# Two attention layers and two expert layers on one core: k's stack filled by one transfer that ScalarE issues, q's three issued by SyncE

## The chip, the cores and the metric

The kernel runs on one core of one Trainium2 chip. The metric is the device time of one execution in microseconds (us). The engines are called PE (TensorE matmul), PEld (TensorE weight load), DVE (VectorE), ACT (ScalarE), POOL (GpSimd) and SP (SyncE). SP computes nothing here: it issues transfers in the order of its program and waits on semaphores between them. A name with q behind it (SPq, ACTq) is the sequencer of that engine, where waits, register operations and the issue of transfers run.

## The reference

Sixteen batches of 256 rows of 128 features pass through four layers. Each adds the layer norm of its result to its input:

```
x = x + ln(attn0(ln(x)));  x = x + ln(experts8(ln(x)));  x = x + ln(attn1(ln(x)));  x = x + ln(experts2_and_shared(ln(x)))

attention: q, k, v = split(x @ W);  16 heads of 8 dims
           scores = q @ k.T / sqrt(8);  (attn1: keys after the query are masked)
           out = softmax(scores) @ v     (attn0: then @ W_o + b_o)
```

The first expert layer sends each row to one of eight experts, the second to one of two beside a shared one.

## The kernel before, in words

**The stacks.** A head has only 8 dims, and q and k are fp32. Each is split into three bf16 parts (high, middle, low), and the product q·k is made as one bf16 matmul over 72 rows: 3 parts of q times 3 parts of k times 8 dims. `q_stack` and `k_stack` hold these 72 rows for all 16 heads and 256 positions, one row being 4096 bf16 values, 8 KB. Every part stands three times in its stack, so that each part of q meets each part of k. Rows 72 to 74 of `q_stack` hold the parts of the negated row maximum (the *shift*), and rows 72 to 74 of `k_stack` are ones: the transposed scores come out of the matmul with the maximum already subtracted.

**How a batch gets its stacks.** PE projects q and k, ACT copies them out (lines 949 to 966), POOL splits off the lower parts (lines 787 to 791, semaphore `split_lo`), SP writes k's and q's parts to DRAM (the *bounces*, lines 635 and 636, 128 partitions each) and reads them back: three transfers of 24 rows for k (line 645), three of 24 rows for q (line 648). Each adds 16 to the semaphore `stacked`. The first score matmul of a batch waits for all six (line 1563, `QK_DMAS = 6`), and so does the next batch's bounce (line 634).

**The shift.** When DVE has all row maxima of a batch (line 1173), POOL splits them, PE transposes them (line 1531), ACT copies them to `mT` (line 944, `max_out`), and SP writes them to rows 72 to 74 of `q_stack` (line 625, `shift`: 48 pieces of 512 bytes). The first transposed-score matmul of that batch waits for it (line 1583).

**The order of work.** Each engine has its own program over *passes*. In a pass, five batches stand at different steps: one is projected and stacked, one has its maxima found, one gets its shift (`fold_max`), one is attended. A pass has 16 slots in the first attention and 12 in the second (the causal one); a slot is one group of transposed scores (line 1590), one group of scores (line 1570) and one exponential on ACT (line 983, into `stage`). Engines run their programs in order, so a wait holds up all that stands behind it on that engine. Of 18 passes with a shift or a stack in each attention, 14 have both. While no batch is attended yet (the first passes of an attention), the pipeline fills.

In SP's program of such a pass, the shift stands between the bounces and the six stack transfers. In ACT's program `max_out` stands in slot 11 of the first attention and slot 9 of the second.

Of the kernel before, what the change touches and what calls it, by code (L numbers as in the profile page):

```python
# [13 lines left out]
BATCHES, SEQ = 16, 256  # L14
TPB = SEQ // P
TILES = BATCHES * TPB
HEADS = 16
HD = D // HEADS
# [7 lines left out]
PARTS = 3  # L26
STACK = PARTS * PARTS * HD
SHIFT = STACK
RING = 4
# [178 lines left out]
def after(eng, sem, count):  # L208

    if not isinstance(count, int) or count > 0:  # L210
        eng.wait_ge(sem, count)


def settled(eng, count):

    return count if isinstance(count, int) else eng.to_reg(count)
# [61 lines left out]
def sandwich_kernel(nc, x_in, w_qkv0, w_o, b_o, r_w, r_b, fw1, fb1, fw2, fb2, w_qkv1, b_qkv1,  # L278
                    gate_w, ew1, eb1, ew2, eb2, sw1, sb1, sw2, sb2, out):
    with ExitStack() as ctx:  # L280
# [47 lines left out]
        q_stack = sb("q_stack", [P, RING, HEADS, SEQ], BF16)  # L328
        k_stack = sb("k_stack", [P, RING, HEADS, SEQ], BF16)
        v = sb("v", [P, RING, TPB, HEADS, VW])  # L330
# [164 lines left out]
        FIRST_LOOPED = 5  # L495

        SORT_PARTS = 4
        QK_DMAS = 2 * PARTS
        N_WEIGHTS_1, N_WEIGHTS_F, N_WEIGHTS_R = 6, 11, 4 + 2 * EXPERTS
        x_rows = x_in.rearrange("b (t p) d -> p (b t) d", p=P)  # L500
        out_rows = out.rearrange("b (t p) d -> p (b t) d", p=P)
# [78 lines left out]
        def _(sp):  # L580
# [40 lines left out]
            def attention(a):  # L621
                def shift(b):

                    sp.wait_ge(sig.mT_sb, b.n + 1)
                    sp.dma_start(q_stack[SHIFT:SHIFT + PARTS, b.ring, :, :], mT[0:PARTS * HEADS, :]).then_inc(sig.shifted, 16)

                def stack(b, fold_max):

                    split = settled(sp, b.n + 1)
                    landed = settled(sp, 16 * QK_DMAS * b.n)  # L630
                    bounced = settled(sp, 16 * (b.n + 1))
                    used = settled(sp, a.through(b, -1) - RING * a.slots + a.slots)
                    sp.wait_ge(sig.split_lo, split)
                    after(sp, sig.stacked, landed)
                    sp.dma_start(qk_dram[b.ring, 1].rearrange("c i h t -> (i h) c t"), qk_parts[:, b.pair, 1]).then_inc(sig.k_bounced, 16)
                    sp.dma_start(qk_dram[b.ring, 0].rearrange("c i h t -> (i h) c t"), qk_parts[:, b.pair, 0]).then_inc(sig.q_bounced, 16)
                    if fold_max:
                        shift(fold_max)
                    sp.wait_ge(sig.k_bounced, bounced)
                    after(sp, sig.st_ps, used)  # L640
                    parts = qk_dram[b.ring].rearrange("s c i h t -> s c i (h t)")
                    every = [HD, PARTS, HEADS * SEQ]
                    blocks = [slice(part * PARTS * HD, (part + 1) * PARTS * HD) for part in range(PARTS)]
                    for rows in blocks:
                        sp.dma_start(k_stack[rows, b.ring, :, :], parts[1].rearrange("c i n -> i c n")).then_inc(sig.stacked, 16)
                    sp.wait_ge(sig.q_bounced, bounced)
                    for part, rows in enumerate(blocks):
                        sp.dma_start(q_stack[rows, b.ring, :, :], parts[0, part].unsqueeze(1).to_broadcast(every))\
                            .then_inc(sig.stacked, 16)

                def iteration(prepare, project, find_max, fold_max, attend, finish, i=None, result=None):
                    if i == BATCHES - 2 and not a.causal:
                        for k in range(2):
                            store(k)
                    if project:
                        stack(project, fold_max)
                        if isinstance(project.n, int) and project.n in (1, 2, 3):
                            load_x(project.n)
                        if i == 1 and not a.causal:
                            load_router()  # L660
                        if i is None and not a.causal:
                            load_expert(project.n - FIRST_LOOPED)
                    elif fold_max:
                        shift(fold_max)
                run_attention(sp, a, iteration)
# [273 lines left out]
        def _(act):  # L939
            def attention(a, before=lambda i: None):  # L940
# [27 lines left out]
                def v_out(b):  # L968
                    act.wait_ge(sig.v_ps, b.n + 1)
                    if isinstance(b.n, int) and b.n == 0:  # L970
                        act.wait_ge(v_ones, 1)
                    after(act, sig.pv_done, PVS * (b.n - RING + 1))
                    act.activation(v[:, b.ring, :, :, 0:HD], ps_shared[a.shared["v"]][:, 0:TPB * D].rearrange("p (t h d) -> p t h d", t=TPB, h=HEADS),
                                   ACT.Copy).then_inc(sig.v_sb, 1)

                def exp(b, u):

                    m, j, heads = a.units_T[u]
                    act.wait_ge(sig.st_ps, a.through(b, u))
                    if u == 0 or m != a.units_T[u - 1][0]:  # L980
                        after(act, sig.pv_done, PVS * b.n + m - RING + 1)
                    q0 = P if a.causal and m % TPB else 0
                    act.activation(probs[:, m % RING, j:j + heads, q0:SEQ],  # L983
                                   ps_st[:, a.bank(b, u, T_BANKS), 0:heads * (SEQ - q0)].rearrange("p (h q) -> p h q", h=heads),
                                   ACT.Exp, scale=SCALE).then_inc(sig.probs, 1)
# [11 lines left out]
                def iteration(prepare, project, find_max, fold_max, attend, finish, i=None, result=None):  # L997
                    for slot in range(a.slots):
                        if slot == 2 and finish:
                            o_out(finish, 1)  # L1000
                        if slot == a.pv_slot[PVS // 2 - 1] + 1 and attend:
                            o_out(attend, 0)
                        if attend:
                            exp(attend, slot)
                        if slot == a.at["xn"] and project:
                            xnT_out(project)
                        if slot == a.at.get("on") and finish:
                            onT_out(finish)
                        if slot == a.at["qk"] and project:
                            qk_out(project)  # L1010
                        if slot == a.at["qk"] + 1 and project:
                            split_hi(project)
                        if slot == a.at["max"] and fold_max:
                            max_out(fold_max)
                        if slot == a.at["v"] and project and not a.causal:
                            v_out(project)
                        if (i, slot) in ROUTE_XT and not a.causal:
                            route_xT(ROUTE_XT[i, slot])
                run_attention(act, a, iteration, before)
# [814 lines left out]
```

## Time and profile before

| what | value |
|---|---|
| median of 3 runs | 941.4 us (940.72 to 945.4) |
| profiled execution, its own time | 943.76 us |
| its span, first to last instruction | 942.0 us |
| PE busy | 858.2 us, 91% |
| DVE, ACT, POOL busy | 57%, 50%, 48% |
| mean granted clock of PE | 0.959 of full speed |
| DMA queue q1 (all that SP issues) | 68291 packets, 89.95 MB, 30.8% of 16 engines |

The span is that of one profiled execution; its own time lies 1.76 us above the span, and 2.4 us above the median of the runs. Busy shares are averages over four layers with different limits. The first attention lasts from about 10 to 315 us, the first expert layer to about 460, the second attention to about 750, the last layer to the end.

### The profile page before, as it was taken

The page shows a single profiled execution, that of the slowest core. Times are in us where ns is not written, and L with a number is a line of the kernel's source. Part 1 is how long each engine was busy: PE and PEld are TensorE (multiplying, and loading weights), DVE is VectorE, ACT ScalarE, POOL GpSimd, SP SyncE. Part 2 cuts the span into 40 slices and gives each one's busy share as a digit, 9 for nine tenths or more (in the row PEclk, how much of TensorE's full clock was granted, in tenths as well). Part 3 has the DMA queues.
Part 4 walks back from the last instruction along what each step waited for, and adds up shares of the span by engine and source line. Part 5 has one row for each costly group of instructions (what it writes and reads, how often), then busy time and mean ns, then how long its engine had stood idle before and what let it go on. Part 6 is the DMA issues. An engine that isn't in the chain of part 4 may idle for free.

```text
span 942.0 us, 22163 instructions
## 1 busy us (share of the span) xinstructions
PE 858.2 (91%) x7299; PEld 595.5 (63%) x7299; DVE 536.7 (57%) x1590; ACT 474.1 (50%) x959; POOL 449.5 (48%) x650
## 2 busy tenths in 40 slices
PE   6799999999988879888879999999999899999995
PEld 3366656666646438777446667667676577777774
DVE  2778778787887363333246776877676513333221
ACT  2176767777756204333113666666665644444442
POOL 5334455555433317777345455665552524444440
PEclk9589999999999889999987999999999999999998
DMA  3454454544312027777643333333331000000000
GB/s 104 128 148 120 134 140 111 146 119 127 97 55 70 11 108 252 289 288 255 175 127 97 112 96 108 99 101 103 102 105 54 3 1 12 12 11 11 11 12 22
DMA packets 70858, 95.97 MB, mean 102 GB/s; under 512 B 8067, under 2 KB 58531, under 8 KB 66179
## 3 DMA queue, kind: packets, MB, share of 16 engines
q1 hardware_dynamic: 68291, 89.95, 30.8%
q0 software_dynamic: 2496, 5.12, 2.0%
q8 instruction: 40, 0.66, 0.3%
q14 instruction: 31, 0.25, 0.1%
HBM read 51.74 MB, written 19.33 MB: 75 GB/s over the span
## 4 chain that ended last, share of the span: by engine, by line
PE 57%; DMA 11%; DVE 11%; issue 8%; POOL 7%; SPq 2%; ACT 2%; DVEq 0%; POOLq 0%; ACTq 0%
PE banks L1605 8%; PE banks L1791 8%; PE banks L1782 8%; PE banks L1570 8%; PE banks L1590 7%; DMA q_stack<-qk_dram 5%; DVE nmax L1173 4%; DMA q_stack<-mT 4%; PE banks L1547 3%; PE banks L1587 3%; POOL routed_y L860 3%; PE banks L1497 2%; POOL work L853 2%; PE banks L1567 2%; PE banks L1615 2%
## 5 line engine op out<-in xcount | busy, mean ns | idle before, releaser
L1173 DVE TENSOR_REDUCE nmax<-banks 128x2 f32<-128x512 f32 (+1 forms) x448 | 298.9, 686 | 131.1 <-PE banks L1570 126.9
L983 ACT ACTIVATE stage<-banks 128x512 f32<-128x512 f32 x448 | 260.3, 600 | 125.2 <-PE banks L1590 121.5
L1570 PE MATMUL banks<-k_stack,q_stack 72*128 72x256 bf16 (+1 forms) x1024 | 181.6, 271 | 18.3 <-DMA q_stack<-qk_dram 10.7
L1590 PE MATMUL banks<-q_stack,k_stack 75*128 75x256 bf16 (+1 forms) x1024 | 172.8, 262 | 4.2 <-DMA q_stack<-mT 2.3
L1570 PEld LDWEIGHTS banks<-k_stack,q_stack 72*128 72x128 bf16 x1024 | 91.7, 101 | 59.2 <-DVE nmax L1173 26.6
L1605 PE MATMUL banks<-stage,v 128*32 128x256 f32 (+1 forms) x2048 | 124.3, 360 | 1.4 <-ACT stage L983 1.4
L1791 PEld LDWEIGHTS banks<-late 128*128 128x128 f32 x768 | 98.9, 192 | 38.2 <-issue 38.2
L1590 PEld LDWEIGHTS banks<-q_stack,k_stack 75*128 75x128 bf16 x1024 | 89.5, 98 | 49.4 <-issue 23.6
L1080 ACT ACTIVATE late<-banks,late 128x512 f32<-128x512 f32 x96 | 66.0, 687 | 83.6 <-PE banks L1782 83.6
L787 POOL TENSOR_TENSOR work<-work 128x512 f32<-128x512 f32 x32 | 37.1, 1158 | 139.6 <-ACT work L966 139.6
L1791 PE MATMUL banks<-late 128*128 128x128 f32 x768 | 99.8, 275 | 0.0
L1782 PE MATMUL banks<-late 128*128 128x512 f32 x192 | 96.5, 598 | 0.0
L1605 PEld LDWEIGHTS banks<-stage,v 128*32 128x32 f32 x2048 | 53.6, 109 | 47.6 <-issue 15.6
L1567 PE MATMUL banks<-mask_q,ident_bf 128*128 128x256 bf16 (+1 forms) x192 | 62.1, 324 | 9.5 <-DVE nmax L1173 6.7
L1587 PE MATMUL banks<-mask_k,ident_bf 128*128 128x256 bf16 (+1 forms) x192 | 60.5, 315 | 2.9 <-DMA q_stack<-mT 1.5
L990 ACT ACTIVATE work<-banks 128x512 f32<-128x512 f32 x64 | 38.3, 598 | 49.4 <-PE banks L1605 49.3
L1497 PE MATMUL banks<-ones_bf 128*128 128x512 bf16 x225 | 57.6, 420 | 2.6 <-POOL ids_i L728 2.2
L1436 DVE TENSOR_TENSOR late<-banks,late 128x512 f32<-128x512 f32 x8 | 5.5, 692 | 90.1 <-PE banks L1791 90.1
L1383 DVE TENSOR_SCALAR work<-banks,late 128x128 f32<-128x128 f32 x78 | 23.8, 348 | 53.9 <-PE banks L1705 53.1
L853 POOL DMA_INDIRECT work<-routed_x,token x39 | 37.9, 972 | 33.6 <-DVE owner L1373 22.1
L904 POOL TENSOR_TENSOR late<-late,neg_half 128x4 f32<-128x4 f32 x8 | 8.1, 1017 | 87.6 <-DVE late L1446 87.6
L813 POOL TENSOR_TENSOR post_rstd<-post_ve,neg_half 128x2 f32<-128x2 f32 x32 | 22.6, 707 | 54.6 <-DVE post_nmean L1221 54.6
(200 smaller groups left out, 1302.6 us busy)
## 6 DMA issues: line engine op xcount, KB each, us to landing
late<-late SPq DMA_DIRECT2D x39, 578.0 KB
k_stack<-qk_dram SPq DMA_DIRECT2D x96, 192.0 KB
q_stack<-qk_dram SPq DMA_DIRECT2D x96, 192.0 KB
qk_dram<-work SPq DMA_DIRECT2D x64, 192.0 KB, 2.3
late<-L_ffn_W SPq DMA_DIRECT2D x16, 256.0 KB, 6.2
late<-routed_y SPq DMA_DIRECT2D x8, 256.0 KB, 4.8
out<-x SPq DMA_DIRECT2D x7, 256.0 KB, 2.3
x<-L_attn_x SPq DMA_DIRECT2D x3, 512.0 KB, 8.1
```

What stands on the lines that cost most here:

```text
L853: pool.indirect_dma_start(s_x[:, ring, :], None, routed_x, bass.IndirectOffsetOnAxis(token[:, s:s + 1], 0))\
L983: act.activation(probs[:, m % RING, j:j + heads, q0:SEQ], ps_st[:, a.bank(b, u, T_BANKS), 0:heads * (SEQ - q0)].rearrange("p (h q) -> p h ...
L1080: act.activation(f_h[:, u % 4, :], hidden_bank(u), ACT.Relu, bias=mb1[:, u // FC, u % FC:u % FC + 1])\
L1173: dve.tensor_reduce(nmax[:, b.pair, qt, h:h + heads], ps_s[:, a.bank(b, u, S_BANKS), :].rearrange("p (h k) -> p h k", h=heads), AX.X, ALU.max,
L1497: pe.matmul(banks[:, 3, :].rearrange("p (n d) -> p n d", d=P), ones_bf[:], wide_ones, start=True, stop=True)
L1567: pe.matmul(bank[:, :, keys - P:keys], ident_bf[:], mask_q[:].unsqueeze(1).to_broadcast([P, heads, P]), start=True, stop=False, skip_group ...
L1570: last = pe.matmul(bank[:, h, :], q_stack[0:STACK, b.ring, h0 + h, qt * P:(qt + 1) * P], k_stack[0:STACK, b.ring, h0 + h, 0:keys], start=n ...
L1587: pe.matmul(bank[:, :, 0:P], ident_bf[:], mask_k[:].unsqueeze(1).to_broadcast([P, heads, P]), start=True, stop=False, skip_group_check=True)
L1590: last = pe.matmul(bank[:, h, :], k_stack[0:SHIFT + PARTS, b.ring, h0 + h, kt * P:(kt + 1) * P], q_stack[0:SHIFT + PARTS, b.ring, h0 + h, ...
L1605: last = pe.matmul(ps_o[VW * j:VW * (j + 1), quarter % 2, q0:SEQ], v[:, b.ring, kt, quarter * HPQ + j, :], probs[:, m % RING, j, q0:SEQ], ...
L1782: pe.matmul(hidden_bank(u), mw1[:, m, c * P:(c + 1) * P], f_xT[:, pair, m, :], start=True, stop=True)\
L1791: last = pe.matmul(y_bank(pair)[:, t, :], f_h[:, u % 4, t * P:(t + 1) * P], mw2[:, m, c, :], start=u == 0 and t == 0, stop=u == UNITS - 1, ...
```

## The change

k's stack is filled by one transfer over all 72 rows instead of three over 24, and ACT issues it, in `stack_k`, one slot after `max_out` (`a.at["v"] + 4`: slot 12 in the first attention, slot 10 in the second). SP issues q's three transfers alone, after waiting for q's bounce, and no longer waits for k's. The roles of the rows change with it: k's parts now stand each three times in a row (a source that repeats), q's three parts are read as a group for each dim, three times. The products that are summed stay the same. `stacked` counts four transfers for a batch instead of six.

```diff
-        QK_DMAS = 2 * PARTS
+        QK_DMAS = 1 + PARTS
...
-                    sp.wait_ge(sig.k_bounced, bounced)
                     after(sp, sig.st_ps, used)
...
-                    every = [HD, PARTS, HEADS * SEQ]
                     blocks = [slice(part * PARTS * HD, (part + 1) * PARTS * HD) for part in range(PARTS)]
+                    sp.wait_ge(sig.q_bounced, bounced)
                     for rows in blocks:
-                        sp.dma_start(k_stack[rows, b.ring, :, :], parts[1].rearrange("c i n -> i c n")).then_inc(sig.stacked, 16)
-                    sp.wait_ge(sig.q_bounced, bounced)
-                    for part, rows in enumerate(blocks):
-                        sp.dma_start(q_stack[rows, b.ring, :, :], parts[0, part].unsqueeze(1).to_broadcast(every))\
-                            .then_inc(sig.stacked, 16)
+                        sp.dma_start(q_stack[rows, b.ring, :, :], parts[0].rearrange("c i n -> i c n")).then_inc(sig.stacked, 16)
...
+                def stack_k(b):
+
+                    bounced = settled(act, 16 * (b.n + 1))
+                    used = settled(act, a.through(b, -1) - RING * a.slots + a.slots)
+                    act.wait_ge(sig.k_bounced, bounced)
+                    after(act, sig.st_ps, used)
+                    act.dma_start(k_stack[0:STACK, b.ring, :, :], qk_dram[b.ring, 1].rearrange("c i h t -> (c i) (h t)").unsqueeze(1)
+                                  .to_broadcast([PARTS * HD, PARTS, HEADS * SEQ])).then_inc(sig.stacked, 16)
...
+                        if slot == a.at["v"] + 4 and project:
+                            stack_k(project)
```

On SP, in a looped pass of the first attention, these rows stood before (a row is a line of the kernel, an operation, what it writes and reads, its shape, and the semaphores that it waits for; `work` holds q's and k's parts):

```order
L635 DMA qk_dram<-work 128x3x256 [waits a_stacked,a_split_lo]
L636 DMA qk_dram<-work 128x3x256
L624 REGISTER_ALU
L625 DMA q_stack<-mT 3x16x256 [waits a_mT_sb]
L645 DMA k_stack<-qk_dram 24x1x4096 [waits a_st_ps,a_k_bounced]
L645 DMA k_stack<-qk_dram 24x1x4096 x2
L648 DMA q_stack<-qk_dram 24x1x4096 [waits a_q_bounced]
L648 DMA q_stack<-qk_dram 24x1x4096 x2
```

At the same place in SP's program of the changed kernel stand these:

```order
L635 DMA qk_dram<-work 128x3x256 [waits a_stacked,a_split_lo]
L636 DMA qk_dram<-work 128x3x256
L624 REGISTER_ALU
L625 DMA q_stack<-mT 3x16x256 [waits a_mT_sb]
L644 DMA q_stack<-qk_dram 24x1x4096 [waits a_q_bounced,a_st_ps]
L644 DMA q_stack<-qk_dram 24x1x4096 x2
```

The three transfers of k are gone from behind the shift, and q's three follow it directly.

On ACT, slots 11 to 13 of the same pass read so before (`stage<-banks` is the exponential of a slot, `mT<-banks` the copy that the shift waits for):

```order
L944 ACTIVATE mT<-banks 64x256 [waits a_shifted]
L979 REGISTER_ALU
L211 REGISTER_ALU [waits a_st_ps]
L983 ACTIVATE stage<-banks 128x512 [waits a_pv_done]
L979 REGISTER_ALU
L983 ACTIVATE stage<-banks 128x512 [waits a_st_ps]
```

And so in the changed kernel:

```order
L939 ACTIVATE mT<-banks 64x256 [waits a_shifted]
L983 REGISTER_ALU
L211 REGISTER_ALU [waits a_st_ps]
L987 ACTIVATE stage<-banks 128x512 [waits a_pv_done]
L216 ISA
L977 DMA k_stack<-qk_dram 72x1x4096 [waits a_st_ps,a_k_bounced]
L983 REGISTER_ALU
L987 ACTIVATE stage<-banks 128x512 [waits a_st_ps]
```

One exponential stands between the copy that releases the shift on SP and the new transfer on ACT. In the second attention the order is the same, one exponential between the two.

## Rows read from the trace of the kernel before

**Rows 1.** The page: the chain that ended last, shares of the span by engine.
```profile
PE 57%; DMA 11%; DVE 11%; issue 8%; POOL 7%; SPq 2%; ACT 2%; DVEq 0%; POOLq 0%; ACTq 0%
```

**Rows 2.** Who waited for q_stack, whole span: us in total, times.
```profile
  PE banks L1570: 10.7, 5
...
  PE banks L1567: 2.8, 2
  PE banks L1590: 2.3, 9
  PE banks L1587: 1.5, 3
```

**Rows 3.** The chain, first attention filling: start us, us, what.
```profile
17.14 0.73 SPq L645
...
20.68 6.59 DMA q_stack<-qk_dram
...
27.31 0.62 PE banks L1570 x2
```

**Rows 4.** DMA activity, 225.6 to 234 us: packets while one batch's stacks land.
```profile
DMA packets 192, 1.18 MB, mean 140 GB/s; under 512 B 48, under 2 KB 48, under 8 KB 48
```

**Rows 5.** Busy time in two stretches (last: clock, DMA share, GB/s): stacks, then bounces.
```profile
225.60:233.90 8.30, 7.93 (x76) 4.85 (x75) 5.99 (x14) 6.28 (x14) 4.51 (x7) 1.00 0.45 142
219.95:221.45 1.50, 1.50 (x22) 0.68 (x22) 1.47 (x6) 0.43 (x2) 1.13 (x4) 1.00 0.93 262
```

**Rows 6.** SP's timeline of a looped pass, first attention: start us, us, line, operation.
```profile
219.06 0.38 SPq L635 DMA_DIRECT2D qk_dram<-work  x1
...
223.29 0.80 SPq L625 DMA_DIRECT2D q_stack<-mT  x1
224.19 2.06 SPq L645 DMA_DIRECT2D k_stack<-qk_dram  x3
226.30 2.01 SPq L648 DMA_DIRECT2D q_stack<-qk_dram  x3
```

**Rows 7.** ACT's timeline of the same pass (last: idle time before it, and releaser).
```profile
222.89 0.38 ACT L944 ACTIVATE mT<-banks 64x256 bf16<-64x256 f32 x1
223.15 1.27 ACT L983 ACTIVATE stage<-banks 128x512 f32<-128x512 f32 x2
225.37 1.08 ACT L983 ACTIVATE stage<-banks 128x512 f32<-128x512 f32 x2 [0.95 <-PE banks L1590]
```

**Rows 8.** DMA activity, 223.2 to 226.2 us, in 40 slices of 75 ns.
```profile
DMA  0000000000000000090001122210000099000500
```

**Rows 9.** PE's timeline behind that shift.
```profile
226.19 0.39 PE L1590 MATMUL banks<-q_stack,k_stack 75*128 75x256 bf16 x2 [0.19 <-DMA q_stack<-mT]
```

**Rows 10.** The second attention, chain, 580 to 585 us.
```profile
580.33 0.04 ACTq L979
...
580.66 0.37 ACT mT L944
...
581.05 2.77 DMA q_stack<-mT
...
583.95 0.28 PE banks L1587
```

**Rows 11.** The second attention, ACT's timeline.
```profile
580.17 0.60 ACT L983 ACTIVATE stage<-banks 128x512 f32<-128x512 f32 x1 [0.18 <-PE banks L1590]
...
581.20 0.60 ACT L983 ACTIVATE stage<-banks 128x512 f32<-128x512 f32 x1 [0.17 <-PE banks L1590]
583.41 0.60 ACT L983 ACTIVATE stage<-banks 128x512 f32<-128x512 f32 x1 [1.62 <-PE banks L1590]
```

**Rows 12.** DMA activity, 236.6 to 239.1 us, in 40 slices of 62.5 ns: GB/s, then queues.
```profile
GB/s 262 533 279 254 287 287 270 262 270 222 123 33 0 0 0 0 0 0 0 0 0 0 0 0 0 0 0 8 8 8 8 8 8 16 8 8 8 25 16 25
...
q8 instruction: 1, 0.02, 4.1%
```

## The prediction, made before the changed kernel ran

> **What bounds the kernel now.** I read the chain of work that ended last first. TensorE holds 57% of it and transfers 11% [rows 1]: the two attentions are paced by PE, and what a stack transfer can be worth is the time in which PE stands still for one. The list of who waited for `q_stack` has that time. Scores (lines 1570 and 1567) waited 10.7 and 2.8 us for the stacks, in 7 places; transposed scores (lines 1590 and 1587) waited 2.3 and 1.5 us for the shift, in 12 places [rows 2]. So the stacks cost PE little, mostly while an attention fills, and the shift stands at PE's door in many passes, each time by a few tenths of a us.
>
> In the first fill the chain is bare: SP issues k's first transfer at 17.14, q's last ends its issue at 20.68, the landing takes 6.59 us more, and PE starts at 27.31 [rows 3].
>
> In a looped pass I read SP, ACT, the transfers and PE side by side. SP issues the bounces from 219.06, the shift at 223.29, k's three at 224.19, q's three at 226.30 [rows 6]. The shift is issued as soon as ACT's copy (222.89, 0.38 us) is done [rows 7]. Its data move about 1.4 us after the issue: in the 75 ns slices from 223.2 the run of small digits, slices 20 to 26, is the shift (224.70 to 225.25), and the two nines at 225.60 are the first rows of k's stack [rows 8]. PE, which had nothing else to do, starts the transposed scores at 226.19 after 0.19 us idle for the shift [rows 9]. In the second attention the same chain runs from `mT` at 580.66 through the shift's 2.77 us to PE at 583.95 [rows 10].
>
> **The change, part by part.**
>
> *What it saves.* A batch's stacks are 144 rows of 8 KB [rows 4]. In the 8.30 us in which they move, the 16 transfer engines are busy 0.45 of the time, that is 7.2 engines' worth; the bounces, over 128 partitions, keep 0.93 of 16 busy [rows 5]. So a 24-row transfer runs on about 8 engines, 18 rows on each, at 0.45 x 16 x 8.3 / 144 = 0.415 us a row. How far the 72-row transfer spreads no row shows. Between 8 engines (9 rows each, nothing saved) and 16 (4.5 rows) I take 12: 6 rows on an engine beside q's 9, so 15 in place of 18, and the stacks land 3 x 0.415 = 1.2 us sooner (bounds 0 and 1.9). SP also saves k's three issues, 2.06 us [rows 6], but the fill shows that engines and not the issue set the landing: 18 rows at 0.415 are 7.5 us, from a first row at about 18.6 to 26. The gain counts only where PE waits: 1.2 us at each of the two fills and up to 1.2 at the five other waits of [rows 2], together 7 x 1.2 = 8.4 at most; several of these waits are shorter than 1.2 us or have another engine close behind, so I take 6 us (bounds 0 and 12, the latter with 16 engines and nothing behind).
>
> The Trainium skill ("DMA: Bandwidth & Descriptors", section "Why a DMA increments its semaphore by 16 and not by 1") lets a transfer use the largest number of engines up to 16 that divides the slowest dimension of both sides; today's 24 rows with 8 dims give 8, as the row's 7.2 bears out, and 72 with 24 would give 12. Its section "Issuing engines are not separate DMA queues" says that transfers issued from several engines share the same 16 and save only issue time; by that alone the gain would be that of the spread, as in the sum.
>
> *What it costs on ACT.* 32 issues. A SyncE issue of 24 rows takes 2.06 / 3 = 0.69 us [rows 6]; ACT's may take 0.4 (the bounce's) to 0.8 (the shift's). The sequencer goes on while the engine computes: at 580.33 it ran a register operation inside an exponential that lasted from 580.17 to 580.77 [rows 10, 11]. The exponential behind the transfer in slot 13 is thus at most some 0.6 us late, and the next one had 0.95 us to spare [rows 7]; in the second attention 1.62 us [rows 11]. Nothing on the path; without that cover it would be 32 x 0.7 = 22 us. ACT's wait for k's bounce is over by then: the bounces had moved by 221.45 [rows 5], and slot 12's place comes at 223.2.
>
> *What it moves.* Here lies the forecast. Before, k's rows stood on SP's queue behind the shift and could not touch it. Now ACT issues them right behind the exponential that starts at 223.15, so at about 223.2 if the sequencer runs ahead and at 223.75 if it waits for the exponential; the shift is issued at 223.29 [rows 6, 7]. In the second attention the exponential starts at 581.20 and the shift is issued at 581.05 [rows 10, 11]. With the same 1.4 us to first data, k's 8 KB rows reach the transfer engines within -0.1 to +0.8 us of the shift's 512-byte pieces. That large and small pieces from two queues get in each other's way the trace shows once: an instruction fetch of 16 KB on queue q8, busy 4.1% of 16 engines in 2.5 us = 1.64 us, began in a run of bounce pieces; 15 engines were done by 237.35, and the last pieces, of one engine, moved only from 238.3 on, at 8 GB/s [rows 12]. The small ones stood still until the large one was through.
>
> The shift's pieces use about three engines (no slice of [rows 8] shows more than 2 tenths), 16 each; k puts 4.5 to 9 rows on each of its engines. The shift can be late by nothing (its pieces are through first) up to 6 x 0.415 = 2.5 us (all of k's rows get ahead; 3.7 with 9). I take three rows, 1.2 us, as the two start nearly together and neither end is nearer. PE already idles for the shift by 0.19 us [rows 9], so nearly all of it is felt; I count 0.3 us as given back by PE's other waits in the pass, an estimate, and 0.9 us stays. Behind PE's wait stand all scores, thus DVE's maxima and ACT's exponentials of the pass. It happens in the 14 passes of each attention that have both a shift and a stack: 28 x 0.9 = 25 us.
>
> *Sum.* -6 + 0 + 25 = +19 us. The profiled execution takes 943.8, so 963; the median lies 2.4 lower: **960 us**.
>
> **The rivals.**
>
> *The shift stays clear* (faster). If ACT issues some 0.5 us after SP, the shift's 0.55 us of data are through first. For it: in the second attention the shift leads by 0.15 us already, and an ACT that waits for its exponential adds 0.6. Against it: in the first attention that wait still leaves an overlap. Only the gain is left: 943.8 - 6 - 2.4 = 935 us. It decides at a shift less than about 0.5 us late on average, where 28 x (0.5 - 0.3) = 6 us eats the gain.
>
> *The shift passes only after all of k's rows.* Then 2.5 us late, 2.2 felt: 28 x 2.2 = 62, and 941.4 + 62 - 6 = 997 us. A strict turn by turn of 16 small pieces with 6 large ones gives this. The Trainium skill ("DMA: Bandwidth & Descriptors", section "Queues, rings and completion order") describes such turns, packet by packet between the queue rows. For it: the piece that held up the bounces was never set aside [rows 12]; against it: that was one large piece, not six in a row.
>
> *Half and half.* The collision costs about 0.5 us a pass, or comes in one attention only and costs little: -6 + 6 = 0, 941 us.
>
> *The spread fails*, k's 72 rows run on 8 engines: no gain, and the collision lasts longer; it lies between the second rival and the forecast.
>
> **How the numbers follow.** Forecast (950 to 978) 0.36; shift clear 0.31; half and half 0.14; all rows ahead, the failed spread among it, 0.19. The range for 8 in 10 takes in the clear case and nearly all of the last: 932 to 1000; if the shift is hit, 948 to 1000. This measurement tells 0.5%, 4.7 us, from no change. Faster 0.31, within 0.5% 0.14, slower 0.55.
>
> **What the profile after would show.** The stacks of the first fill land about 1 us sooner and PE's wait there shrinks from 10.2 us between k's first issue and PE's start to about 9. From `mT` on ACT to the shift's landing it is 3.2 us now [rows 10]; I expect over 4, in most passes, as the main thing that PE waits for in the two attentions, with passes about 0.9 us longer. A second DMA queue appears. ACT's busy time stays; a gap of some 0.5 us shows behind the slot's exponential. I am wrong if the shift still lands 2.8 us after its issue, if ACT's exponentials wait for their own sequencer on the path, or if the stacks land no sooner.

## The result, and the profile after

| | before | after |
|---|---|---|
| median, same chip, 6 runs each | 944.99 us (940.72 to 947.38) | 1020.92 us (1005.02 to 1026.77) |
| ratio, 95% interval | 1 | 1.0713 (1.0657 to 1.0768) |
| profiled execution, its span | 942.0 us | 1021.7 us (its own time 1023.49) |
| PE busy | 858.2 us | 889.2 us |
| mean granted clock of PE | 0.959 | 0.917 |

The change costs 7.1%, and the time lies outside the predicted range of 932 to 1000 us. The ratio goes by the two fastest executions of the changed kernel (1005.02 and 1015.26 us), as the other four, the profiled one among them, were over 1.5% above the fastest; by the medians of all six the change costs 8.0%, and the profiled execution that is read below spans 79.7 us (8.5%) more than the one before.

**Where the time went.** The page of the changed kernel, from its parts on busy time (engine, us, share, instructions), queues (packets, MB, share of 16 engines) and the chain that ended last, which answers to [rows 1]:

```profile
PE 889.2 (87%) x7299; PEld 612.7 (60%) x7299; DVE 537.7 (53%) x1590; ACT 475.3 (47%) x959; POOL 449.8 (44%) x650
...
q10 hardware_dynamic: 2688, 18.88, 7.1%
...
PE 55%; DMA 17%; DVE 10%; POOL 7%; issue 7%; ACT 2%; SPq 0%; DVEq 0%; POOLq 0%; ACTq 0%
DMA q_stack<-mT 12%; PE banks L1611 9%; PE banks L1596 7%; PE banks L1797 7%; PE banks L1576 7%; PE banks L1788 7%; PE banks L1553 3%; DVE nmax L1179 3%; PE banks L1593 3%; POOL routed_y L855 2%; POOL work L848 2%; PE banks L1573 2%; DMA work<-routed_x,token 2%; PE banks L1621 2%; DMA q_stack<-qk_dram 1%
```

The share of transfers on the chain has gone from 11 to 17%, and one transfer alone, the shift (`q_stack<-mT`), holds 12% of the span. Who waited for `q_stack` after the change (us in total, times), the list that answers to [rows 2]:

```profile
  PE banks L1596: 55.5, 14
...
  PE banks L1593: 5.7, 5
...
  PE banks L1576: 5.3, 1
...
  PE banks L1573: 2.2, 2
```

Line 1596 is the former 1590 and line 1593 the former 1587 (transposed scores, which wait for the shift), 1576 and 1573 the former 1570 and 1567 (scores, which wait for the stacks). The waits for the stacks fell from 13.5 to 7.5 us, so 6.0 us were saved. The waits for the shift rose from 3.8 to 61.2 us: 57.4 us more. PE's busy time rose by 889.2 - 858.2 = 31.0 us for the same 7299 matmuls. Together 57.4 + 31.0 - 6.0 = 82.4 us, where the span grew by 79.7: these three terms are the whole growth of the profiled execution to within 3 us.

**One late pass.** SP's and ACT's timelines of a looped pass of the first attention (start us, us, engine, line, operation), which answer to [rows 6] and [rows 7]. First SP:

```profile
297.87 0.79 SPq L625 DMA_DIRECT2D q_stack<-mT  x1
298.76 2.05 SPq L644 DMA_DIRECT2D q_stack<-qk_dram  x3
```

Then ACT:

```profile
297.47 0.38 ACT L939 ACTIVATE mT<-banks 64x256 bf16<-64x256 f32 x1
297.59 0.76 ACTq L977 DMA_DIRECT2D k_stack<-qk_dram  x1
297.73 0.60 ACT L987 ACTIVATE stage<-banks 128x512 f32<-128x512 f32 x1
```

ACT's sequencer ran ahead of its engine and issued k at 297.59, before the exponential behind which the transfer stands in the program had begun, and while the copy to `mT` was still running. SP can issue the shift only once that copy is done, at 297.87. So k is 0.28 us ahead. The transfers' activity shows what that does, in two stretches that follow each other (packets of both queues and their sizes, then each queue's packets, MB and share). 299.0 to 302.3 us:

```profile
DMA packets 87, 0.64 MB, mean 194 GB/s; under 512 B 9, under 2 KB 9, under 8 KB 9
...
q10 hardware_dynamic: 81, 0.59, 65.6%
q1 hardware_dynamic: 6, 0.05, 5.8%
```

302.3 to 304.6 us:

```profile
DMA packets 96, 0.30 MB, mean 132 GB/s; under 512 B 14, under 2 KB 62, under 8 KB 62
...
q1 hardware_dynamic: 91, 0.29, 50.3%
```

In the first stretch 81 of the 84 packets of ACT's queue q10 moved, k's 72 rows of 8 KB among them, and not one packet between 512 bytes and 2 KB, the size of the shift's pieces ("under 512 B" and "under 2 KB" are both 9). In the second stretch that class has 62 - 14 = 48 packets: the whole shift. The two did not take turns. The chain has the landing:

```profile
297.87 6.61 DMA q_stack<-mT
```

That is 6.61 us from issue to landing; it was 2.77 [rows 10]. PE's timeline behind it, which answers to [rows 9]:

```profile
299.53 0.39 PE L1596 MATMUL banks<-q_stack,k_stack 75*128 75x256 bf16 x2
...
304.53 0.61 PE L1596 MATMUL banks<-q_stack,k_stack 75*128 75x256 bf16 x2 [3.95 <-DMA q_stack<-mT]
```

PE idles 3.95 us where it idled 0.19, and the same pair of matmuls then takes 0.61 us instead of 0.39. The busy times by stretch show the second cost (us, then PE, PEld, DVE, ACT, POOL with their instructions, then the granted clock, DMA share, GB/s):

```profile
296.50:300.60 4.10, 4.08 (x42) 2.58 (x40) 3.73 (x12) 3.07 (x8) 1.25 (x3) 1.00 0.31 92
300.60:304.53 3.93, 0.00 (x1) 0.01 (x1) 1.37 (x3) 0.44 (x1) 2.39 (x4) 0.74 0.59 144
304.53:310.00 5.47, 5.47 (x32) 3.21 (x33) 1.38 (x2) 2.58 (x5) 0.00 (x0) 0.56 0.17 52
310.00:313.00 3.00, 2.88 (x31) 2.03 (x33) 2.31 (x5) 2.64 (x6) 1.01 (x1) 1.00 0.00 0
```

The clock was at its upper level (2.4 GHz) until PE stood still for 3.93 us. In the 5.5 us that follow it is 0.56, nearly all at the lower level (1.2 GHz). Then it is back. Another whole pass, from one bounce to the next, 226.97 to 249.97 us, has the sum of both costs:

```profile
226.97:249.97 23.00, 17.76 (x156) 11.52 (x156) 13.16 (x34) 11.90 (x27) 8.38 (x14) 0.85 0.41 92
```

And before, at the same place:

```profile
219.06:234.97 15.91, 15.54 (x156) 10.22 (x156) 12.97 (x34) 11.80 (x27) 8.38 (x14) 1.00 0.34 104
```

The pass is 7.09 us longer. In it the shift, issued at 231.28, took 7.62 us to land, 4.85 more than 2.77, and the same 156 matmuls took 17.76 - 15.54 = 2.2 us more. That is 7.05 us.

**A pass that is not late.** In the second attention SP issues the shift at 661.73 (0.78 us), and ACT k behind it. ACT's timeline there, which answers to [rows 11]:

```profile
661.34 0.36 ACT L939 ACTIVATE mT<-banks 64x256 bf16<-64x256 f32 x1
661.88 0.60 ACT L987 ACTIVATE stage<-banks 128x512 f32<-128x512 f32 x1 [0.17 <-PE banks L1596]
662.04 0.77 ACTq L977 DMA_DIRECT2D k_stack<-qk_dram  x1
664.09 0.60 ACT L987 ACTIVATE stage<-banks 128x512 f32<-128x512 f32 x1 [1.62 <-PE banks L1596]
```

k is 0.31 us behind the shift here, and the chain shows the shift as it was, which answers to [rows 10]:

```profile
661.73 2.77 DMA q_stack<-mT
664.50 0.12 issue
664.62 0.28 PE banks L1593
```

The transfers from 662.9 to 663.6 us:

```profile
DMA packets 46, 0.02 MB, mean 33 GB/s; under 512 B 1, under 2 KB 46, under 8 KB 46
```

All 46 are small, and k's rows move only behind them. So 0.3 us decides which transfer moves first, and the first one moves whole. It is so in every pass by the start of each packet: in the 15 late ones at least 68 of k's 72 rows begin before the shift's first piece, in the 13 others all 48 pieces begin before k's first row. Over the whole trace k is issued 0.17 to 0.40 us ahead of the shift in all 14 passes of the first attention that have both and in the first such pass of the second; there the shift lands 5.9 to 7.6 us after its issue. In the other 13 passes of the second attention k comes 0.29 to 1.14 us behind, and the landing takes 2.7 to 2.8 us, as before.

**The first fill.** The chain of the changed kernel, which answers to [rows 3]:

```profile
17.20 0.74 SPq L644
...
18.68 7.12 DMA q_stack<-qk_dram
25.80 0.04 issue
25.84 0.62 PE banks L1576 x2
```

ACT issues k at 16.57 here, and PE starts 25.84 - 16.57 = 9.3 us later, where it was 10.2.

### The profile page after: what moved, and what is told of

It reads as the page before. It is cut to its first block, busy times and chain, and to the rows that moved or that the text cites. A ratio compares the mean times of both kernels' runs of the same rounds, so it can differ in the third digit from the quotient of the medians.

```text
span 1021.7 us, 22133 instructions
## 1 busy us (share of the span) xinstructions
PE 889.2 (87%) x7299; PEld 612.7 (60%) x7299; DVE 537.7 (53%) x1590; ACT 475.3 (47%) x959; POOL 449.8 (44%) x650
## 3 DMA queue, kind: packets, MB, share of 16 engines
q10 hardware_dynamic: 2688, 18.88, 7.1%
## 4 chain that ended last, share of the span: by engine, by line
PE 55%; DMA 17%; DVE 10%; POOL 7%; issue 7%; ACT 2%; SPq 0%; DVEq 0%; POOLq 0%; ACTq 0%
DMA q_stack<-mT 12%; PE banks L1611 9%; PE banks L1596 7%; PE banks L1797 7%; PE banks L1576 7%; PE banks L1788 7%; PE banks L1553 3%; DVE nmax L1179 3%; PE banks L1593 3%; POOL routed_y L855 2%; POOL work L848 2%; PE banks L1573 2%; DMA work<-routed_x,token 2%; PE banks L1621 2%; DMA q_stack<-qk_dram 1%
## 5 line engine op out<-in xcount | busy, mean ns | idle before, releaser
L1596 PE MATMUL banks<-q_stack,k_stack 75*128 75x256 bf16 (+1 forms) x1024 | 180.5, 271 | 55.5 <-DMA q_stack<-mT 55.5
L1576 PE MATMUL banks<-k_stack,q_stack 72*128 72x256 bf16 (+1 forms) x1024 | 186.7, 277 | 12.5 <-DVE nmax L1179 5.7
L1611 PE MATMUL banks<-stage,v 128*32 128x256 f32 (+1 forms) x2048 | 137.7, 391 | 1.4 <-ACT stage L987 1.4
L1576 PEld LDWEIGHTS banks<-k_stack,q_stack 72*128 72x128 bf16 x1024 | 95.8, 103 | 50.8 <-DVE nmax L1179 21.1
L1611 PEld LDWEIGHTS banks<-stage,v 128*32 128x32 f32 x2048 | 56.5, 115 | 54.9 <-issue 22.2
```

Of the source, the lines that this page charges most:

```text
L1576: last = pe.matmul(bank[:, h, :], q_stack[0:STACK, b.ring, h0 + h, qt * P:(qt + 1) * P], k_stack[0:STACK, b.ring, h0 + h, 0:keys], start=n ...
L1596: last = pe.matmul(bank[:, h, :], k_stack[0:SHIFT + PARTS, b.ring, h0 + h, kt * P:(kt + 1) * P], q_stack[0:SHIFT + PARTS, b.ring, h0 + h, ...
L1611: last = pe.matmul(ps_o[VW * j:VW * (j + 1), quarter % 2, q0:SEQ], v[:, b.ring, kt, quarter * HPQ + j, :], probs[:, m % RING, j, q0:SEQ], ...
```

## The experiments

Each result is the ratio to the kernel before on the same chip, with its 95% interval. The two columns of PE are of the profiled execution (of the changed kernel, the one at 1023.49 us). "Lead" is how long the shift is issued ahead of k; minus is behind. The first pass of an attention that has both transfers has no attended batch, and the table leaves its lead out where it lies outside the range given. There k came 0.3 to 0.4 us ahead of the shift after the change and with a third of k ahead (second attention), and with slots 14 and 13 (both attentions). With k ahead in the second attention its leads are 0.16 us in the first attention and -0.34 in the second. In the two kernels with k behind everywhere SP issues k in that pass, 0.8 to 0.9 us behind the shift.

| kernel | lead, first attention | lead, second | PE waits for the shift | PE busy | ratio |
|---|---|---|---|---|---|
| before | 0.8 to 0.9 | 0.9 | 3.8 us | 858.2 us | 1 |
| after | -0.17 to -0.40 | 0.29 to 1.14 | 61.2 | 889.2 | 1.0713 (1.0657, 1.0768) |
| k in slot 14 | 2.1 | 0.3 to 1.1 | 12.0 | 859.2 | 1.0067 (1.0032, 1.0102) |
| k in slot 13 | 0.54 to 0.92 | 0.3 to 1.1 | 11.9 | 851.4 | 0.9989 (0.9958, 1.0020) |
| a third of k ahead | -0.16 to -0.39 | 0.3 to 1.1 | 33.6 | 878.8 | 1.0476 (1.0430, 1.0522) |
| k ahead in the second attention | 2.1 | -0.47 to -0.59 | 48.6 | 883.7 | 1.0738 (1.0688, 1.0788) |
| one queue, k ahead | -0.8 | -0.8 | 105.9 | 918.0 | 1.1553 (1.1495, 1.1610) |
| one queue, k behind | 0.9 | 0.9 | 4.3 | 856.1 | 0.9957 (0.9932, 0.9982) |
| the same again | 0.9 | 0.9 | 3.7 | 857.5 | 0.9931 (0.9905, 0.9956) |
| the same, k in three | 0.9 | 0.9 | 3.8 | 859.1 | 1.0000 (0.9971, 1.0029) |
| ACT issues in fills only | (one queue) | (one queue) | 4.5 | 856.9 | 0.9942 (0.9908, 0.9976) |
| slot 14, behind everywhere | 2.1 | 0.3 to 1.1 | 3.5 | 858.8 | 0.9987 (0.9950, 1.0024) |
| slot 13, behind everywhere | 0.55 to 0.62 | 0.3 to 1.1 | 4.0 | 860.1 | 0.9930 (0.9897, 0.9962) |

The theory that these traces suggest: whichever of the two transfers is issued first moves whole, and a shift that comes second waits for all of k's rows (A in the first expectations). Its rivals: ACT's issue holds up its own engine (B); the new transfers themselves are slower (C); two queues slow each other whatever the order.

**k two slots later in the first attention.**

```diff
-                        if slot == a.at["v"] + 4 and project:
+                        if slot == a.at["v"] + (4 if a.causal else 6) and project:
```

> The changed kernel, with ACT's issue of k's transfer two slots later in the first attention (slot 14 instead of 12), so behind the shift's issue on SP. Theory A (first come, first served: k's rows, issued 0.2 us ahead of the shift, hold the shift's small pieces up until they are through): the shift lands within about 3 us of its issue in 13 of the 14 passes of the first attention, and only the two passes without an attended batch (one in each attention) stay late; time 0.99 to 1.01 of before. Theory B (ACT is held up by issuing, 0.77 us each): unchanged, 1.06 to 1.08. Theory C (the new transfers themselves are slower, 72 rows with a repeated source and q read as a group): unchanged, 1.06 to 1.08.

949.5 us (940.5 to 953.3). Two landings of the shift from its chain, in a pass that has no attended batch (where ACT has no exponentials to hold the transfer back) and in a looped one:

```profile
42.00 7.19 DMA q_stack<-mT
...
78.55 2.79 DMA q_stack<-mT
```

The 13 looped passes are clear. Only the first pass with both transfers in each attention stays late (k 0.40 and 0.32 us ahead, landings 7.19 and 6.42 us). A move by two slots on ACT removes nearly all of the 7%, with all 32 issues on ACT, the new transfers and the second queue still there; that refutes the first two rivals. The third is not tested here: k's first row moves some 1.5 us after its issue, and with a lead of 2.1 us the shift has landed by then. The next kernel tests it.

**k one slot later.**

```diff
-                        if slot == a.at["v"] + 4 and project:
+                        if slot == a.at["v"] + (4 if a.causal else 5) and project:
```

> ScalarE issues k one slot later in the first attention (slot 13), the second attention as in the changed kernel. Theory A (it is a matter of which is issued first, and a short lead of the shift is enough): k comes 0.5 to 1.5 us behind the shift, the shift lands 2.7 to 3.0 us after its issue in the looped passes, and the time is that of the kernel with slot 14, 943 to 952 us, or a little less as the stacks land sooner. Rival B (the two share the engines while both move, so that the lead must cover the shift's whole transfer): the shift lands 3.5 to 5 us after its issue in the 13 looped passes, 960 to 995 us.

942.45 us. ACT's timeline shows the new place of the transfer, behind the exponentials of two slots instead of inside the copy to `mT`:

```profile
189.40 0.38 ACT L939 ACTIVATE mT<-banks 64x256 bf16<-64x256 f32 x1
189.66 1.19 ACT L987 ACTIVATE stage<-banks 128x512 f32<-128x512 f32 x2
190.40 0.77 ACTq L977 DMA_DIRECT2D k_stack<-qk_dram  x1
```

The shift of this pass, issued at 189.80, has a lead of 0.60 us and lands after 2.89 us by the chain. A lead far shorter than the shift's own transfer is enough, and two queues do not slow the shift when it is issued first.

**Only a third of k ahead.** ACT issues 24 of the 72 rows in slot 12, and SP the other 48 behind the shift (`QK_DMAS = 2 + PARTS`).

```diff
-                    act.dma_start(k_stack[0:STACK, b.ring, :, :], qk_dram[b.ring, 1].rearrange("c i h t -> (c i) (h t)").unsqueeze(1)
-                                  .to_broadcast([PARTS * HD, PARTS, HEADS * SEQ])).then_inc(sig.stacked, 16)
+                    act.dma_start(k_stack[0:PARTS * HD, b.ring, :, :], qk_dram[b.ring, 1, 0].rearrange("i h t -> i (h t)").unsqueeze(1)
+                                  .to_broadcast([HD, PARTS, HEADS * SEQ])).then_inc(sig.stacked, 16)
```

> ACT issues only the first third of k's rows (24 of 72) in slot 12; SP issues the other 48 rows in one transfer behind the shift, then q's three. Theory A: the dose falls: 3 rows on each of 8 engines get ahead of the shift instead of 6 on 12, the shift lands 1.3 to 2.5 us later than before in the same 15 passes instead of 3 to 5, and the time is 1.02 to 1.04 of before. Theory B: ACT issues as often and nearly as long as in the changed kernel, so 1.06 to 1.07. Theory C says nothing sharp: 1.05 to 1.07.

987.0 us. The same 15 passes are late, but the shift lands after 4.2 to 5.7 us instead of 5.9 to 7.6, and PE's largest wait for it is 3.1 us instead of 5.1 (the list of PE's waits: us in total, times, longest):

```profile
PE banks L1599 <- DMA q_stack<-mT: 29.9, 14, 3.1
```

Fewer rows ahead, a shorter delay: 1.4 to 2.9 us above the 2.8 us of a clear shift, where all 72 rows cost 3.1 to 4.8. The ratio came out above what was expected, because the expectation left out the clock: PE's busy time rose by 20.6 us here.

**k ahead in the second attention, clear in the first.**

```diff
-                        if slot == a.at["v"] + 4 and project:
+                        if slot == (a.at["max"] if a.causal else a.at["v"] + 6) and project:
```

> The first attention as in the kernel with slot 14 (k well behind the shift), and in the second attention k is issued in the slot of the copy to mT, right behind that copy in ScalarE's program, so that it goes out as the copy starts and 0.2 to 0.5 us ahead of the shift. Theory A (order of issue): the second attention, clear until now, becomes the slow one: shift landings of 5.5 to 7.5 us in some 13 passes, each 3 to 5 us and its share of a lower granted clock longer: 949.5 + 13 x 5 = 1015 us (990 to 1045). Rival B (something of the first attention makes the shift late, such as its longer slots or its bounces; the second can bear k's transfer at any place): landings stay at 2.8 us and the time at 945 to 955 us.

1012.0 us, and the two attentions have changed places. ACT's timeline in the second:

```profile
604.79 0.77 ACTq L977 DMA_DIRECT2D k_stack<-qk_dram  x1
604.97 0.37 ACT L939 ACTIVATE mT<-banks 64x256 bf16<-64x256 f32 x1
```

The chain there:

```profile
605.36 6.91 DMA q_stack<-mT
612.27 0.12 issue
612.39 0.39 PE banks L1593
```

And PE's waits over the whole execution:

```profile
PE banks L1593 <- DMA q_stack<-mT: 46.0, 15, 4.4
...
PE banks L1596 <- DMA q_stack<-mT: 2.6, 9, 0.4
```

Nothing of the first attention is needed for the loss. The first attention of this kernel also narrows the point at which it turns: in its first pass with both transfers the shift is issued at 42.22 and k at 42.38, 0.16 us behind. The transfers from 43.6 to 44.13 us:

```profile
DMA packets 49, 0.02 MB, mean 45 GB/s; under 512 B 2, under 2 KB 49, under 8 KB 49
```

Of the shift's 48 pieces 47 move here, before the first row of 8 KB. In the changed kernel 0.17 us the other way (shift 104.26, k 104.09) gave a landing of 6.01 us.

**One queue, k ahead of the shift.** SP waits for the copy to `mT`, issues k's transfer, then the shift, then q's three; ACT issues nothing.

```diff
+                    after(sp, sig.st_ps, used)
+                    sp.wait_ge(sig.k_bounced, bounced)
+                    if fold_max:
+                        sp.wait_ge(sig.mT_sb, copied)
+                    sp.dma_start(k_stack[0:STACK, b.ring, :, :], ...).then_inc(sig.stacked, 16)
                     if fold_max:
                         shift(fold_max)
-                    after(sp, sig.st_ps, used)
...
-                        if slot == a.at["v"] + 4 and project:
-                            stack_k(project)
```

> SyncE issues everything: it waits for the copy to mT, then issues k's single transfer of 72 rows, then the shift, then q's three. One queue, no transfer on ScalarE, k ahead of the shift by one issue (about 0.7 us). Theory A (what counts is that k's rows stand ahead of the shift's pieces on the engines they share, whichever engine issues them): the shift lands 6 to 7 us after its issue, as in the changed kernel's first attention, and now in the passes of both attentions, some 28 of them, each with 0.7 us more of issue; first attention some 85 us longer as in the changed kernel, second some 60 to 90 us longer, 1060 to 1110 us in all. Rival B (it takes a second queue, or ScalarE as the issuer, to hold the shift up): the shift lands 2.8 us after its issue, the passes lose the 0.7 us of issue alone, 28 x 0.7 = 20 us, 955 to 965 us.

1091.1 us. Shifts land 5.0 to 6.6 us after their issue (6 to 7 were expected), now in both attentions:

```profile
PE banks L1591 <- DMA q_stack<-mT: 55.2, 14, 4.9
PE banks L1588 <- DMA q_stack<-mT: 50.7, 15, 4.8
```

It takes neither ACT nor a second queue: what costs is k's rows ahead of the shift. PE's busy time is 918.0 us here. In the four kernels with 14 or more late passes it rises with the waits, 20.6 us for 29.8 more of waiting, 25.5 for 44.8, 31.0 for 57.4, 59.8 for 102.1: half a us and more for each us that PE stands still. With two late passes nothing can be told (+1.0 us with slot 14, -6.8 with slot 13), as the kernels without a late shift already differ by 4 us (856.1 to 860.1).

**One queue, k behind the shift.** SP issues k's transfer between the shift and q's three; ACT issues none.

```diff
+                    sp.wait_ge(sig.k_bounced, bounced)
+                    sp.dma_start(k_stack[0:STACK, b.ring, :, :], ...).then_inc(sig.stacked, 16)
                     sp.wait_ge(sig.q_bounced, bounced)
```

> The new transfers (one of 72 rows for k, three of 24 for q), but all four issued by SP behind the shift, as the six were before. Theory A: no shift is late, time 0.985 to 1.00 of before, the gain coming from the wider spread of k's rows where PE waits for stacks. Theory B: the same, since ACT issues nothing. Theory C: the stacks land later than before and PE waits for them, 1.03 or more.

937.2 us, and 937.1 in a second set of runs beside the two kernels below:

> The one-queue kernel once more (SyncE issues k's single transfer behind the shift, then q's three), beside the two others on the same chip: 934 to 940 us, 0.4% below the kernel before. If it comes out at the time of before, the gain seen first was that chip's.

This keeps the single transfer and gives up ACT's issue, and it is 0.4 to 0.7% faster than before. The third kernel of that set splits k's transfer into three of 24 rows again:

```diff
+                    for part, rows in enumerate(blocks):
+                        sp.dma_start(k_stack[rows, b.ring, :, :], parts[1, part].unsqueeze(1).to_broadcast([HD, PARTS, HEADS * SEQ]))\
+                            .then_inc(sig.stacked, 16)
```

> One queue, everything behind the shift, k's stack in the changed kernel's arrangement (each part three times in a row), but filled by three transfers of 24 rows instead of one of 72. Theory A (what the one-queue kernel gains, 0.4%, comes from the spread of 72 rows over 12 engines and from two issues less): the gain goes, 940 to 944 us, and the passes with further loads are 17.2 to 17.7 us long again. Rival B (the gain comes from the roles of the rows, or is none): 935 to 939 us.

943.05 us: the gain is gone, so it belongs to the one transfer over 72 rows. The stretch in which the 144 rows of one batch move, first with one transfer (clock, DMA share and GB/s last):

```profile
220.82:228.05 7.23, 6.87 (x69) 4.13 (x66) 5.27 (x12) 5.88 (x13) 3.78 (x5) 1.00 0.58 163
```

Then with three:

```profile
223.44:231.14 7.70, 7.33 (x71) 4.30 (x69) 5.74 (x13) 6.00 (x13) 4.05 (x6) 1.00 0.46 153
```

The single transfer has 0.58 of the engines busy instead of 0.46, but a row then takes 0.58 x 16 x 7.23 / 144 = 0.466 us instead of 0.394, and the stacks of this batch are through only 0.47 us sooner. Such stretches differ from pass to pass (6.5 to 9.7 us); over the 28 passes of either trace that have a shift and a stack, the packets' own times give 8.36 us on average with three transfers and 7.50 with one, 0.86 us sooner, at 0.420 and 0.472 us a row. PE's waits for the stacks fell from 12.6 us with three transfers to 10.1 with one; where the rest of the 6 us lies is not settled.

**ACT issues k in fills only**, and SP behind the shift elsewhere.

```diff
-                        if slot == a.at["v"] + 4 and project:
+                        if slot == a.at["v"] + 4 and project and not fold_max:
...
+                    if fold_max:
+                        sp.wait_ge(sig.k_bounced, bounced)
+                        sp.dma_start(k_stack[0:STACK, b.ring, :, :], ...).then_inc(sig.stacked, 16)
```

> ACT issues k's transfer only in passes that have no shift (the first two batches of each attention); in all others SP issues it behind the shift. Theory A: no shift is late, and the stacks of the two fills land about 1 to 2 us sooner: 0.98 to 1.00 of before, at or a little below the kernel where SP issues all. Theory B: at most four issues on ACT, nothing to see: 0.99 to 1.00. Theory C: 1.03 or more.

936.3 us, faster than the kernel before and the changed one, and no different from one queue: what two queues give to a fill is too little to tell.

**ACT issues k behind the shift everywhere.** First with slot 14 and, in the two passes with a shift and no attended batch, SP behind the shift:

```diff
-                        if slot == a.at["v"] + 4 and project:
+                        if slot == a.at["v"] + (4 if a.causal else 6) and project and (attend or not fold_max):
...
+                    if fold_max and not attend:
+                        sp.wait_ge(sig.k_bounced, bounced)
+                        sp.dma_start(k_stack[0:STACK, b.ring, :, :], ...).then_inc(sig.stacked, 16)
```

> ScalarE issues k in slot 14 of the first attention and slot 10 of the second where a batch is attended or no shift stands in the pass; in the two passes with a shift and no attended batch SyncE issues k behind the shift. So no shift has k ahead of it anywhere, and the stacks of the fills keep their gain. Theory A: all shifts land in 2.7 to 2.9 us, the first fill is 0.9 us shorter than in the kernel before, and what the kernel with slot 14 lost in its two late passes (2 x 4 to 5 us) comes back: 936 to 943 us. Rival B (the two late passes cost nothing, and the stacks that land later in the looped passes are what slot 14 lost): 947 to 951 us.

941.8 us, no change from before that can be told, with every shift clear. Then the same with slot 13:

```diff
-                        if slot == a.at["v"] + (4 if a.causal else 6) and project and (attend or not fold_max):
+                        if slot == a.at["v"] + (4 if a.causal else 5) and project and (attend or not fold_max):
```

> As the kernel in which no shift has k ahead of it, with slot 13 in place of slot 14 in the first attention: ScalarE issues k about 0.6 us behind the shift, and SyncE issues it behind the shift in the two passes with a shift and no attended batch. Theory A: all shifts land in 2.7 to 2.9 us, the stacks land as early as they can on two queues, and the time is 930 to 938 us, some 6 us (two late shifts) below the kernel with slot 13 alone. Rival B (ScalarE's issue in looped passes gains nothing over one queue): 934 to 938 us as with one queue. The two differ by less than this measurement tells unless A comes out at its lower end.

936.8 us, 0.7% faster than before and level with one queue. The two late passes are worth 6 to 8 us, as slot 13 without and with them shows (0.9930 and 0.9989) and slot 14 likewise (0.9987 and 1.0067). That slot 14 gives its gain away because the stacks land one slot later is likely (PE waits 9.5 us for the stacks with it, 6.1 with slot 13), but the intervals of the two overlap.

## Why the prediction was wrong, point by point

- **The step that failed** is the size of the shift's delay: "I take three rows, 1.2 us ... 28 x 0.9 = 25 us". No pass lies in the middle. The changed kernel has 15 passes with k's whole transfer ahead and 13 with none, and of the two ends that the prediction kept, "its pieces are through first" and "all of k's rows get ahead", each is true of one attention (but for one pass of the second). The term measured 57.4 us of waits instead of 25. The 0.3 us a pass that were counted as given back did not come back either: the pass at 226.97 grew by the whole 4.85 us of its late landing, and by the slower matmuls on top.
- **The upper end was too low.** Six rows at 0.415 us made 2.5 us. In the first stretch shown above, 65.6% of 16 engines for 3.3 us on 72 rows is 0.48 us a row, so 2.9 us for six, and the shift landed 3.8 us late there and up to 4.85 where the experts' weights are loaded as well. The row's price was read in a stretch with fewer engines busy at once. Rows alone do not make up the 3.8 us: the shift's first piece moves 4.47 us after the issue here and 1.44 in the pass at 661.73, so 3.0 us lie ahead of it; the other 0.8 lie behind it, while q's rows move too, and no run isolates them.
- **A term was missing**: the clock. Every price was taken at the granted clock 1.00 of [rows 5], and the sum held PE's busy time fixed. It grew by 31.0 us, as the clock fell to the lower level where PE stood still for some 4 us, and matmuls ran at that level for some us after.
- **The order at the start** was in the prediction: "if the sequencer runs ahead", k goes out at about 223.2 against 223.29. It ran ahead, by 0.17 to 0.34 us against the shift in the looped passes. In the second attention the shift's lead of 0.15 us was seen too, and it became 0.29 and more. The rows gave the sign of each attention; the prediction averaged over them and took one cost for both.
- **The rivals.** "The shift passes only after all of k's rows" (997 us, chance 0.19) was the mechanism of the first attention, and "the shift stays clear" that of the second. "Half and half" named a collision in one attention only, but as one that costs little, and put 941 us on it.
- **Right**: the gain of -6 us in the waits for the stacks (13.5 to 7.5; 6.1 us are left in the kernel with slot 13 in which no shift is late), though its 1.2 us for a batch is rather 0.9, by the kernels with one and three transfers; the 12 engines, as 2688 packets in 32 transfers are 84 each, 72 rows and 12 more, where the six transfers of [rows 4] have 48 more, 8 each; ACT's issue costs nothing on the path (0.77 us each by the timeline, and ACT's busy time is 475.3 against 474.1); the place of the loss, and its sign.

## What to carry to other kernels

A transfer that is put on another queue is no longer ordered behind what it stood behind: work out which of the two is issued first, to a tenth of a us, for each loop by itself, and do not take a mean where the order decides. A small transfer that the next matmul waits for should be issued first; 0.3 us of lead was enough here, and one slot in the other engine's program turned +7% into nothing. Where a wait of several us on PE is priced, price the slower matmuls behind it too.

## What the runs showed of the hardware

- Two transfers on two queues did not take turns row by row: 81 of 84 packets of the one moved before any of the 48 of the other, when it was issued 0.28 us ahead; with a lead of 0.16 us the other way 47 of 48 pieces moved first. The Trainium skill ("DMA: Bandwidth & Descriptors", section "Queues, rings and completion order") says that an engine drains a whole packet, typically 9 to 17 descriptors, of one queue row before it turns to the next. The prediction took one row of the trace for such a packet; by an estimate from the page's figure k's six rows and one completion on an engine are less than one packet, and so would be pushed through whole. The trace agrees with it in that reading, 81 of 84. What a transfer with more rows on an engine would do, no run here shows.
- The same page's section "Issuing engines are not separate DMA queues" says that issuing from several engines saves only issue time. That bears out: one queue at 0.9931 and two at 0.9930 (slot 13, behind everywhere) are level.
- The sequencer of ACT issued the transfer before the exponential ahead of it in the program had begun (297.59 against 297.73), so the place in the program was no place in time.
- After PE stood still for 3.93 us its clock was 0.56 in the next 5.5 us, and a pair of matmuls took 0.61 us instead of 0.39; in another late pass, with a mean clock of 0.85, the same 156 matmuls took 2.2 us more.
- A row of 8 KB took 0.394 us with 0.46 of the engines busy and 0.466 us with 0.58 busy (0.420 and 0.472 over 28 passes): with 15 rows instead of 18 on the fullest engines the stacks took 7.50 us instead of 8.36, 10% less and not 17%.
